# Routing, experts, shared expert and the norm of the sums in one stage

### What is the reference?

```python
def _L0_ffn_ref(hidden_states, w_router, gate_up_proj, down_proj, w_gate, w_up, w_down):
    E = 16; H = 256; F = 512; TOP_K = 1
    x = hidden_states.reshape(-1, h)
    logits = x @ w_router.T
    _, top_idx = jax.lax.top_k(logits, TOP_K)
    mask = jax.nn.one_hot(top_idx, E, dtype=logits.dtype).sum(axis=1)
    scores = jax.nn.sigmoid(logits) * mask
    masked_inputs = scores.T[:, :, None] * x[None, :, :]
    gate_up = jnp.einsum('eth,ehf->etf', masked_inputs, gate_up_proj)
    gate, up = jnp.split(gate_up, 2, axis=-1)
    expert_out = jnp.einsum('etf,efh->eth', up * jax.nn.silu(gate), down_proj)
    shared = jax.nn.silu(x @ w_gate.T) * (x @ w_up.T) @ w_down.T
    return (shared + expert_out.sum(axis=0)).reshape(b, s, h)

x = x + _L0_xattn_ref(ctx_1024, _layernorm(x), ...)
x = x + _L0_ffn_ref(_layernorm(x), ...)          # the change acts here
x = x + _L1_xattn_ref(_layernorm(x), ctx_1024, ctx_1024, ...)
x = x + _L1_ffn_ref(_layernorm(x), ...)
```

### What was edited?

The shared expert's weights are loaded and split in the stage of the norm. Routing, experts, shared expert and the norm of the sums become one function, one block of engine programs. Shared groups 0 to 2 are issued on TensorE ahead of the experts, with the routing in five parts between their chunks on VectorE; group 3 is issued after the experts. In the experts the weights are the stationary operand, so hidden comes out turned, with 128 columns a matmul. Loads run three blocks ahead (four before), and the loops over blocks are written out. The gathers add into `x` by DMA. The norm goes group by group, with a root by iteration on VectorE. The weights of the second attention are loaded at the stage's start. The diff, cut:

```diff
 def norm_and_route(nc, g, io):
             def _(sp):
+                for i, name in enumerate(("gate", "up", "down")):
+                    sp.dma_start(raw[i][:, :, :], io[f"L0_ffn_w_{name}_T"].rearrange("(c p) n -> p c n", p=P)).then_inc(raw_in[i], 16)
                 sp.dma_start(router[:, :, :], ...)
             def _(pool):
+                for i in range(3):
+                    pool.wait_ge(wh_set, i + 1)
+                    pool.tensor_tensor(g.shared_l[i][:, :, :], raw[i][:, :, :], g.shared_h[i][:, :, :], ALU.subtract).then_inc(wl_set, 1)
             def _(act):
+                for i in range(3):
+                    act.wait_ge(raw_in[i], 16)
+                    act.activation(g.shared_h[i][:, :, :], raw[i][:, :, :], ACT.Copy).then_inc(wh_set, 1)
                 norm.root(act)
-def route_tokens / run_experts / shared_expert / add_rows
+def run_mixture(nc, g, io):
+    EARLY = 3
+    AHEAD = 3
...
+                def load_weights(j):
+                    q = j % AHEAD
+                    expert = sp.value_load(g.block_expert[0:1, j:j + 1], min_val=0, max_val=E - 1)
+                    wait(sp, e_upped, j - AHEAD + 1)
+                    sp.dma_start(w_in[q][:, :, :], in_dram[:, bass.ds(expert, 1), :, :]).then_inc(w_in_in[q], 16)
+                    wait(sp, e_summed, j - AHEAD + 1)
+                    sp.dma_start(w_out[q][:, :, :], out_dram[:, bass.ds(expert, 1), :, :]).then_inc(w_out_in[q], 16)
...
+            def _(pool):
+                for t in range(NT):
+                    pool.wait_ge(scaled, t + 1)
+                    pool.indirect_dma_start(g.rows_in[:, :], ..., g.xn[:, t, :], None).then_inc(scattered, 16)
+                for n, (high_w, low_w) in enumerate(splits):
+                    pool.wait_ge(wh_set, n + 1)
+                    pool.tensor_tensor(low_w[:, :, :], raw[n][:, :, :], high_w[:, :, :], ALU.subtract).then_inc(wl_set, 1)
+                for j in range(BLOCKS):
+                    pool.wait_ge(result_set, j + 1)
+                    pool.dma_start(results_dram[:, j, :], result[j % 2][:, :]).then_inc(stored[j % 2], 16)
+                for par in range(2):
+                    pool.wait_ge(stored[par], 16 * len(range(par, BLOCKS, 2)))
+                for t in range(NT):
+                    if t < TILES * EARLY:
+                        pool.wait_ge(added, t // TILES + 1)
+                    pool.indirect_dma_start(g.x[:, t, :], None, g.rows_out[:, :], ...,
+                                            compute_op=ALU.add).then_inc(routed[t // TILES], 16)
...
+                def expand(out, j, half, done):
+                    for f in range(FC):
+                        at = half * F + f * P
+                        for c in range(KC):
+                            ins = pe.matmul(out[j % 2][:, f * P:(f + 1) * P], w_in[j % AHEAD][:, c, at:at + P], rowsT[j % 2][:, c, :],
+                                            start=(c == 0), stop=(c == KC - 1))
+                    ins.then_inc(done, 1)
...
+                for n in range(FC * EARLY):
+                    shared(n, 0)
+                    if n == 0:
+                        count()
+                down(EARLY - 1)
+                pe.wait_ge(row_set, 1)
+                turn_rows(0)
+                for j in range(BLOCKS):
+                    if j + 1 < BLOCKS:
+                        turn_rows(j + 1)
+                    pe.wait_ge(rowsT_set, j + 1)
+                    pe.wait_ge(w_in_in[j % AHEAD], 16 * (j // AHEAD + 1))
+                    wait(pe, e_hidden_set, j - 1)
+                    expand(gate_ps, j, 0, e_gated)
+                    expand(up_ps, j, 1, e_upped)
+                    if j:
+                        contract(j - 1)
+                contract(BLOCKS - 1)
+                pe.wait_ge(e_hidden_set, BLOCKS)
+                for n in range(FC * EARLY, FC * GROUPS):
+                    shared(n, FC * EARLY)
+                down(GROUPS - 1)
+                pe.wait_ge(result_set, BLOCKS)
+                for b in range(NB):
+                    turn_sums(b)
...
+            def _(dve):
+                route(0)
+                for n in range(FC * EARLY):
+                    shared(n)
+                    if n < 4:
+                        route(n + 1)
+                    elif n == 4:
+                        scale_queries()
+                    if n % FC == 1 and n > FC:
+                        add(n // FC - 1)
+                add(EARLY - 1)
...
+                for n in range(FC * EARLY, FC * GROUPS):
+                    shared(n)
+                normalise(0)
+                normalise(1)
+                for b in range(NB):
+                    low_x(b)
+                    grp = b // 2 + 2
+                    if b % 2 and grp < GROUPS:
+                        if grp == GROUPS - 1:
+                            add(grp)
+                        normalise(grp)
```

More of the change, by code:

```diff
@@ L884, in route_tokens @@
         block_f = sb("r_block_f", [P, BLOCKS])
-        count_ps = ctx.enter_context(nc.psum_tensor("r_count_ps", [P, NT, E], F32))
-        total_ps = ctx.enter_context(nc.psum_tensor("r_total_ps", [P, NT, E], F32))
+        sw_h, sw_l = g.shared_h, g.shared_l
+        silu, hidden = [sb(f"s_silu{i}", [P, N]) for i in range(2)], [sb(f"s_hidden{i}", [P, N]) for i in range(2)]
+        hid_h, hid_l = sb("s_hid_h", [P, FC, N], F32R), sb("s_hid_l", [P, FC, N], F32R)
+        rows, rowsT = [sb(f"e_rows{i}", [P, D]) for i in range(AHEAD)], [sb(f"e_rowsT{i}", [P, KC, P]) for i in range(2)]
@@ L887, in route_tokens @@
+        small = [psum(f"m_small{i}", [P, KC, S]) for i in range(2)]
+        count_ps, total_ps = (small[0][:, i, :].rearrange("p (t e) -> p t e", e=E) for i in range(2))
+        rowsT_ps, result_ps = small[0][:, :, 0:P], small[1][:, 0, :]
         const_set, ones_set, hot_set, counted = sem("r_const_set"), sem("r_ones_set"), sem("r_hot_set"), sem("r_counted")
         top_set, score_set, scaled = sem("r_top_set"), sem("r_score_set"), sem("r_scaled")
-        row_set, scattered, chain = sem("r_row_set"), sem("r_scattered"), sem("r_chain")
@@ L891, in route_tokens @@
-        with nc.Block() as block:
+        row_set, blocks_set, scattered, chain = sem("r_row_set"), sem("r_blocks_set"), sem("r_scattered"), sem("r_chain")
+        gated, upped, silu_set, hidden_set = sem("s_gated"), sem("s_upped"), sem("s_silu_set"), sem("s_hidden_set")
+        high, low, summed, added = sem("s_high"), sem("s_low"), sem("s_summed"), sem("s_added")
+        rows_in = [sem(f"e_rows_in{i}") for i in range(AHEAD)]
+        w_in_in, w_out_in = [sem(f"e_w_in_in{i}") for i in range(AHEAD)], [sem(f"e_w_out_in{i}") for i in range(AHEAD)]
@@ new lines, in run_mixture @@
+        rows_turned, rowsT_set = sem("e_rows_turned"), sem("e_rowsT_set")
+        e_gated, e_upped, e_silu_set, e_hidden_set = sem("e_gated"), sem("e_upped"), sem("e_silu_set"), sem("e_hidden_set")
+        e_summed, result_set = sem("e_summed"), sem("e_result_set")
+        stored = [sem(f"e_stored{i}") for i in range(2)]
+        routed = [sem(f"g_routed{i}") for i in range(GROUPS)]
+        rstd_set, normed = sem("g_rstd_set"), sem("g_normed")
+        turned, xh_set, xl_set = sem("g_turned"), sem("g_xh_set"), sem("g_xl_set")
@@ new lines, in run_mixture, with _, load_rows @@
+        raw_in, raw_set, wh_set, wl_set = sem("g_raw_in"), sem("g_raw_set"), sem("g_wh_set"), sem("g_wl_set")
+        in_dram = io["L0_ffn_gate_up_proj"].rearrange("e (c p) f -> p e c f", p=P)
+        out_dram = io["L0_ffn_down_proj"].rearrange("e (c p) d -> p e c d", p=P)
+        rows_dram = g.rows_in[:, :].rearrange("(j p) d -> p j d", p=P)
+        results_dram = g.rows_out[:, :].rearrange("(j p) d -> p j d", p=P)
+        with nc.Block() as block:
+            @block.sync
+            def _(sp):
+                def load_weights(j):
[5 more added lines that the diff above has]
+                    sp.dma_start(w_out[q][:, :, :], out_dram[:, bass.ds(expert, 1), :, :]).then_inc(w_out_in[q], 16)
+                def load_rows(j):
+                    wait(sp, rows_turned, j - AHEAD + 1)
+                    sp.dma_start(rows[j % AHEAD][:, :], rows_dram[:, j, :]).then_inc(rows_in[j % AHEAD], 16)
+                for dst, name in zip(raw, ("Wq", "Wk", "Wv", "Wo")):
+                    sp.dma_start(dst[:, :, :], io[f"L1_xattn_{name}_T"].rearrange("(c p) n -> p c n", p=P)).then_inc(raw_in, 16)
+                sp.dma_start(g.bias_q[:, :], io["L1_xattn_bq"]).then_inc(raw_in, 16)
+                sp.dma_start(g.bias_k[:, :], io["L1_xattn_bk"]).then_inc(raw_in, 16)
+                sp.dma_start(g.bias_v[:, :], io["L1_xattn_bv"].partition_broadcast(P)).then_inc(raw_in, 16)
+                sp.dma_start(g.bias_o[:, :], io["L1_xattn_bo"].partition_broadcast(P)).then_inc(raw_in, 16)
+                sp.wait_ge(blocks_set, 1)
+                for j in range(AHEAD):
+                    load_weights(j)
+                sp.wait_ge(scattered, 16 * NT)
```

(166 more changed lines are left out.)

408 lines of the change are left out of this document (93 added, 315 removed).

### What did one profiled run look like?

One profiled execution on the slowest core, in us unless ns is written; L12 is line 12 of the kernel. 1 busy time (PEld: TensorE's weight loads), 2 busy tenths in 40 slices (PEclk: granted clock), 3 DMA queues, 4 the chain that ended last, 5 costly groups with the idle time before them and its releaser, 6 DMA issues. The chain is left out here.

```text
span 1731.7 us, 27639 instructions
## 1 busy us (share of the span) xinstructions
PE 1482.0 (86%) x9264; PEld 1148.6 (66%) x9264; DVE 1042.9 (60%) x2134; ACT 872.6 (50%) x2185; POOL 457.3 (26%) x400
## 2 busy tenths in 40 slices
PE   4899999999999999743999869289999648999996
PEld 3677777777777878641666558156565447888885
DVE  5887777777777776570333233657777763444442
ACT  2676767676767677540111122256565314444542
POOL 6110101010101010033000030433231014777774
PEclk9999999999999999956999979589999858999998
DMA  3200000000000000006999520100000132444442
GB/s 112 104 13 2 13 1 14 1 15 1 14 1 14 1 1 2 1 7 225 324 314 315 180 86 1 31 25 7 13 7 1 55 102 85 119 122 122 122 119 34
DMA packets 70708, 118.00 MB, mean 68 GB/s; under 512 B 6864, under 2 KB 50896, under 8 KB 70576
## 3 DMA queue, kind: packets, MB, share of 16 engines
q1 hardware_dynamic: 61408, 99.66, 17.4%
q0 software_dynamic: 9168, 16.65, 4.2%
HBM read 97.68 MB, written 18.61 MB: 67 GB/s over the span
## 5 line engine op out<-in xcount | busy, mean ns | idle before, releaser
L435 ACT ACTIVATE a_p<-a_s,a_negmax 128x512 f32<-128x512 f32 x256 | 176.0, 688 | 157.4 <-DVE a_negmax L603 115.7
L603 DVE TENSOR_REDUCE a_negmax<-a_s 128x1 f32<-128x512 f32 x256 | 176.0, 688 | 49.1 <-PE a_s L298 39.1
L207 POOL TENSOR_TENSOR a_o_l<-a_o,a_o_h 128x256 fp32r<-128x256 f32 x64 | 47.0, 734 | 560.5 <-ACT a_o_h L460 560.5
L1517 ACT ACTIVATE h_probs<-h_scores,h_negmax 128x256 f32<-128x256 f32 x256 | 117.8, 473 | 83.5 <-DVE h_negmax L1684 83.5
L307 PE MATMUL a_t<-ident,a_p 128*128 128x128 f32 x1024 | 157.0, 276 | 0.7 <-DVE a_pT L618 0.7
L307 PEld LDWEIGHTS a_t<-ident,a_p 128*128 128x128 f32 x1024 | 120.7, 140 | 53.0 <-issue 18.4
L1929 POOL TENSOR_TENSOR n_w_l<-n_raw,n_w_h 128x768 fp32r<-128x768 f32 x64 | 118.4, 1850 | 75.9 <-ACT n_w_h L1972 75.9
L597 DVE TENSOR_TENSOR a_k_hl<-a_k_p,a_k_hl 64x512 fp32r<-64x512 f32 x128 | 88.1, 689 | 70.6 <-ACT a_k_hl L418 69.6
L325 PE MATMUL a_out_p<-a_pT,a_v 128*64 128x256 f32 x1024 | 124.6, 385 | 0.0
L297 PE MATMUL a_s<-a_k_hl,a_q_hh 128*128 128x512 f32 x256 | 108.6, 424 | 8.8 <-ACT a_p L435 6.8
L1684 DVE TENSOR_REDUCE h_negmax<-h_scores 128x4 f32<-128x1024 f32 x64 | 78.0, 1220 | 49.7 <-PE h_scores L1611 49.7
(11 more groups left out here) (330 smaller groups left out, 4199.4 us busy)
## 6 DMA issues: line engine op xcount, KB each, us to landing
e_w_in<-in_L_ffn_gate_up_proj SPq DMA_DIRECT2D x31, 1024.0 KB, 7.3
n_raw<-in_L_ffn_w SPq DMA_DIRECT2D x64, 384.0 KB, 3.0
e_w_out<-in_L_ffn_down_proj SPq DMA_DIRECT2D x31, 512.0 KB, 5.0
rows_in<-a_zeros SPq DMA_DIRECT2D x1, 3968.0 KB, 15.6
e_rows<-rows_in SPq DMA_DIRECT2D x31, 128.0 KB, 4.8
rows_out<-e_result POOLq DMA_DIRECT2D x31, 128.0 KB, 4.7
x<-in_x SPq DMA_DIRECT2D x8, 256.0 KB, 2.7
a_ctx_in<-in_ctx SPq DMA_DIRECT2D x8, 256.0 KB, 3.0
```

The costliest lines, as they stand in the source:

```text
L435: act.activation(probs[j][:, :], scores[j % 2][:, :], ACT.Exp, bias=negmax[:, j:j + 1], accum_out=total[:, r % 2, j % 2, j // 2:j // 2 + 1 ...
L603: dve.tensor_reduce(negmax[:, j:j + 1], scores[j % 2][:, :], AX.X, ALU.max, negate=True).then_inc(max_set, 1)
L1517: ins = act.activation(probs[s % 4][:, j, :], scores[s % 2][:, j // 2, j % 2, :], ACT.Exp, bias=negmax[:, s % 4, j:j + 1], accum_out=total ...
```

### What were the times without the change?

| | us |
|---|---|
| time, median of three runs (1734.27 to 1735.82) | 1735.16 |
| the profiled execution | 1733.34 |
| its span | 1731.7 |
| TensorE busy, of the span | 1482.0 (86%) |
| VectorE, ScalarE, GpSimd busy | 1042.9, 872.6, 457.3 |
| routing: first instruction to the last scatter's issue | 763.5 to 795.7 |
| first matmul of gate and up to the last result of the experts | 806 to 992.3 |
| shared expert: first load; first matmul; last sum added | 998.5; 1010.3; 1084.1 |
| sum, norm and split: first load to last split | 1084.9 to 1123.5 |
| second attention: first instruction | 1124.8 |

### What did the forecast say?

TensorE alone was taken to bound the two long stages, its holes to be filled: experts begin at about 828, end at about 1001, and after a 44 us tail the second attention starts at about 1048, 76 us earlier; 1660 us, between 1638 and 1688.

### Faster or slower?

The kernel now needs 2.9% less time.

| | before | after |
|---|---|---|
| time, median of four runs, us | 1734.95 (1734.27 to 1735.82) | 1682.14 (1679.34 to 1691.37) |
| ratio | | 0.9705 [0.9672, 0.9737] |
| the profiled execution; its span, us | 1733.34; 1731.7 | 1679.34; 1677.6 |
| stage's first instruction | 763.5 | 765.8 |
| first matmul of gate of the experts | 806.0 | 839.8 |

The kernel became 52.8 us faster by the medians, 54.1 by the profiled spans. All of it lies between routing and the second attention: that stretch took 361.3 us and takes 301.5. The start came 2.3 us later, and 3.4 us were lost behind it.

What follows compares the result with a forecast made beforehand.

Steps and rivals of the forecast that it cites:

- filled holes of TensorE: Between routing's norm and the second attention: TensorE's holes of some 45, 18 and 41 us are what the change can fill.
- norm ahead of routing, delayed by loading the shared weights there: Ahead of the stage: loading and splitting the shared weights holds the norm back by about 3 us.
- stage's start to the experts, with three groups: Beside routing: three shared groups need 54 us, some 8 more for VectorE's routing and half clock; experts begin at about 828.
- experts: Expert blocks: without turns of hidden, 5.4 us a block, 5.5 with busy queues; the experts end at about 1001.
- experts' end to the second attention: Behind the experts: last group, gathers and norm overlap, tail 44 us; second attention starts at about 1048, 76 us earlier.
- the scatters hide: Beside routing: the scatters hide beside the three shared groups, which need 54 us and some 8 more.
- a block of the experts at 5.5 us: Experts: 5.82 us falls to 5.4 without turns; queues busy 0.93 and loads three blocks ahead make it 5.5.
- The slower route: Experts: exposed weight loads of short matmuls, 32 of 0.195 us in 31 blocks, add about 190 us; 1850 us, slower 0.04.
- The tail: Behind the experts: last group, gathers and norm overlap in 44 us, bounded by gathers of 1.3 us and four norms of 5.

### Why was the prediction right on the side and 22 us short in size?

The forecast was 1660 us, with 1638 to 1688 as its range; measured were 1682.14. It expected a gain of 75 us, from filled holes of TensorE above all; the gain was 52.8.

**The main cause of the gain is that TensorE's idle time between the start of routing and the second attention fell from 97.9 to 41.3 us**, in a stretch that shrank from 361.3 to 301.5 us. The forecast named this cause: the stages ran one after another, and the times in which TensorE stood between them are what the change can fill. Three shares, from runs and from the two traces:

- At the front shared groups run while rows are routed and scattered. With the three groups held back until the scatters were done the kernel took 1700.42 us, so this overlap alone is worth 18.3 us.
- Weights as the stationary operand: put into the kernel before alone, they gave 1724.59 us, 11.4 less, mostly because each of 31 blocks takes 5.52 us and not 5.82 (9.3 us). Inside the kernel after, the merged one, 7.3 us of it are seen (experts 186.3 to 179.0 us).
- The back: the 18.0 us in which TensorE waited for the shared weights to be loaded and split are gone, since both are done in the stage of the norm; and the last shared group runs beside gathers and norm, which leaves 22.0 us idle behind the experts instead of 35.6. Of TensorE's idle time this is the largest share (31.6 of 56.6 us), but it is read from the two traces; no run took it out alone.

The terms of the prediction, each against its measurement:

| term | forecast, us | measured | |
|---|---|---|---|
| norm ahead of routing, delayed by loading the shared weights there | 3 | 2.3 | held |
| stage's start to the experts, with three groups | 61.5 | 74.0 | **12.5 short** |
| experts | 173 (31 blocks of 5.5 and 2.5 without a name) | 179.0 | **6 short** |
| experts' end to the second attention | 47 (44 and 3 without a name) | 48.5 | held |
| rest of the program | 0 | +3.4 | not foreseen |

**The step that failed most: "the scatters hide".** The forecast gave the three early groups 54 us and routing 8, and the scatters that run beside them nothing. They hide and disturb. Beside them TensorE stood for 6.95 us and then ran 5.5 us at a granted clock of 0.50 (1.2 instead of 2.4 GHz). With the scatters moved behind the early shared work (one run) the gate and up products of the three groups, twelve chunks, took 53.7 us instead of 62.2. So 8.5 us of the 12.5 belong to the scatters. In that kernel the work of the three groups, their last products included, ended 63.1 us after the stage's start (828.85 − 765.7), so 54 and 8 were about right without the scatters. The first suspect was another: the experts' weights, whose loads fill the queues (408 GB/s) in that very hole. With those loads put off the queues carried 109 GB/s there, the hole was 6.83 us, and the kernel took 1683.76 us. The suspicion was wrong. Of the rest, 2.1 us lie between the third group's last product and the first gate of the experts (837.73 to 839.8), where the first rows are turned and copied, for which the forecast has no term; no run took this out.

**The second step: a block of the experts at 5.5 us.** The forecast had 5.4 us for TensorE's work and 0.1 for busy queues, with loads three blocks ahead. A block without a wait did take 5.52 us, so the price of TensorE's own work was about right, but the mean is 5.77 (179.0 / 31). The forecast blamed busy queues; the cause is the order in one of them. A block's rows are asked for behind the down weights of the block before, which wait for a buffer, and so only some 5.2 us before they are turned, which is also the median from issue to landing. With six buffers for rows, asked for three blocks earlier, the experts took 171.7 us, the kernel 1674.54, and the queues moved as much (300 GB/s). The forecast of 173 us is reached in that kernel and not in the one that was predicted.

**The slower route did not come.** The forecast's slower case was that the weight loads of the short matmuls are exposed, which would have cost some 190 us. Each of the short matmuls has a load of 192 ns, and 16 of them still take 1.79 us, against 1.72 for four long ones: 0.07 us a product where 3.1 were feared. The Trainium skill, "TensorE: Matmul & The Clock Gate", section "The mechanism", says that a load overlaps with matmuls in flight only when its group of rows differs; the same section has a load into the background weight buffer pulled ahead of them. The 1.79 us fit the second and not the first, since these loads fill all 128 rows.

**The tail held, by two errors that cancel.** The forecast's 44 us went by 16 gathers of 1.3 us and four norms of 5 us, one after the other. A gather with an add is issued every 1.84 us, 29.4 us for 16; but three of the four norms begin beside the gathers, and only the last stands behind them. So 48.5 us were measured for 47, and that this term came out is luck.

**Where two of the three early groups stand matters little.** With one group beside routing and three behind the experts the kernel took 1686.88 us, with an interval that overlaps the merged kernel's: the experts began 27 us sooner and the tail was 29.6 us longer. Against no group beside routing (1700.42 us) the first group gains 13.5 us and the next two 4.7 together, which is within the spread of the runs.

Open: the 3.4 us behind the second attention's start were not traced to a cause. They are not one execution's chance: from the reduction of the second attention's mask to the end the kernel before takes 604.8 us, the merged kernel 608.1, and its five traced variants 608.0 to 609.2. Open as well is how the scatters make the engines behind TensorE late (below).

### What carries over to other kernels?

A hole of 42 us that is filled gives back less than 42: here the overlap at the front was worth 18. The work in it ran at a granted clock of 0.50 for its first 3.6 us, waited while VectorE served the routing, and was disturbed by the scatters beside it. Add up idle time of the bounding engine before and after, stretch by stage, before you look for causes; and where a load comes late although the queues have room, read the issuing queue in order, as an issue may stand behind one that waits for something else. A suspect that is busy in the same microseconds is not a cause until it has been moved away alone.

### What did the runs show of the hardware that was not expected?

While GpSimd issues indirect scatters, the engines that wait for TensorE go on late: in the merged kernel ScalarE 4.0 us and VectorE 9.0 us after the recorded end of the last matmul that they waited for (792.28 to 796.26, and 795.07 to 804.07); for VectorE that is 4.4 us after the silu that it needs as well (799.66). With only one early group, VectorE started its add under the scatters at 800.00 where the matmuls' records end at 794.17. Beside the indirect gathers of the tail TensorE's longest wait inside the shared group is 2.23 us, for VectorE's split, and with the scatters moved away its longest wait within the twelve early chunks is 2.07 us.

A scatter beside TensorE does not always cost as much. Where the scatters were held until the twelve chunks were done, the third group's last products ran beside them, and the add that waits for these products came 1.25 us after their recorded end (828.85 to 830.10); in the merged kernel, with no scatter beside it, it came 0.04 us after (837.73 to 837.77). And the lateness is no fixed one: with the first experts' weights put off it was 2.4 us behind the products of the first group's sum (796.04 to 798.48), 5.3 behind the next gate (797.43 to 802.70) and 8.9 behind the next up (798.83 to 807.71).

Whether the signals come late or the matmuls end later than recorded isn't told apart by any run. The Trainium skill, "Perfetto Trace Analysis", section "Summary: the profiler window per engine type", says that the recorded end of a TensorE instruction is an estimate and that the signal's way to the other engines lies outside the record.

Also new: 16 matmuls of 128 columns, each with its own full weight load, go at 0.112 us apiece. And an indirect gather that adds costs GpSimd 1.84 us from one to the next, a plain scatter of the same rows 1.27, and a plain gather in the kernel before 1.25 for the most part.
